# First constants on ScalarE's queue, later constants behind Wk, norms ahead of the wait for constants, and the first K chunk between Q chunks

### What does this kernel compute?

```python
# x: (2, 8192, 1024), layernorm without weights; attention has 16 heads of 64
def attn(X):                                     # X = layernorm(x)
    Q, K, V = X @ W_q + b_q, X @ W_k + b_k, X @ W_v + b_v
    Q, K = (Q / 32).reshape(n, 16, l, 64), (K / 32).reshape(n, 16, l, 64)
    A = softmax(einsum('neax,nebx->neab', Q, K), axis=2)
    return (diagonal(A)[..., None] * V.reshape(n, 16, l, 64)).reshape(n, l, 1024) @ W_o + b_o
x = x + attn(layernorm(x))
# feed-forward: one of 8 experts for each token (argmax of router logits), 1024 -> 4096 -> 1024
x = x + expert_ffn(layernorm(x))
```

### What does the change do?

The loads of the five constants that are needed first move from SyncE's queue to ScalarE's. SyncE issues the sixteen other loads of constants only when Wk has landed. VectorE waits for the first constants, and scales the two biases, behind the four norms and turns instead of ahead of them. The first K chunk is projected behind six Q chunks, its swap and diagonal behind the seventh, and the eighth Q chunk comes last; VectorE's evictions follow the same order.

```diff
@@ -378,8 +378,8 @@
 
 
             e.wait_ge(sINA, N_INA)
-            for _ in chain(*[xlt(0, i) for i in range(4)], *[proj(0, 0, c) for c in range(DC)],
-                           proj(0, 1, 0), swap_k(0, 0), diag(0, 0)):
+            for _ in chain(*[xlt(0, i) for i in range(4)], *[proj(0, 0, c) for c in range(6)],
+                           proj(0, 1, 0), proj(0, 0, 6), swap_k(0, 0), diag(0, 0), proj(0, 0, 7)):
                 pass
             new_ring(ONE_BANK)
             n = 0
@@ -508,6 +508,8 @@
 
         @blk.scalar
         def _(e):
+            for sb, srcap in first_loads:
+                e.dma_start(out=sb[:], in_=srcap).then_inc(sINA, 16)
             n = 0
             for w in range(NR):
                 for r in range(64):
@@ -691,9 +693,6 @@
                                        ALU.mult, ALU.add).then_inc(vSL, 1)
 
             e.memset(ZERO[:], 0.0).then_inc(vI, 1)
-            e.wait_ge(sINA, N_INA)
-            step(e.tensor_scalar(BQS[:], BQS[:], SCALE, None, ALU.mult))
-            step(e.tensor_scalar(BKS[:], BKS[:], SCALE, None, ALU.mult))
             norm(0, 0)
             norm(0, 1)
             xlt(0)
@@ -702,10 +701,15 @@
             norm(0, 3)
             xlt(2)
             xlt(3)
-            for c in range(DC):
+            e.wait_ge(sINA, N_INA)
+            step(e.tensor_scalar(BQS[:], BQS[:], SCALE, None, ALU.mult))
+            step(e.tensor_scalar(BKS[:], BKS[:], SCALE, None, ALU.mult))
+            for c in range(6):
                 query(0, c)
             key(0, 0)
+            query(0, 6)
             swap_k(0, 0)
+            query(0, 7)
             ring, base = ONE_BANK, kM
             for c in range(1, DC + 1):
                 key(0, c)
@@ -825,8 +829,8 @@
                     load_xr(w + 1, t)
 
             load_xa(0)
-            for sb, srcap in first_loads:
-                e.dma_start(out=sb[:], in_=srcap).then_inc(sINA, 16)
+
+            e.wait_ge(sW[1], 16)
             for sb, srcap in later_loads:
                 e.dma_start(out=sb[:], in_=srcap).then_inc(sINB, 16)
             e.wait_ge(vI, 1)
```

### What did one profiled run look like?

One profiled execution on the slowest core, in us unless ns is written; L12 is line 12 of the kernel. 1 busy time (PEld: TensorE's weight loads), 2 busy tenths in 40 slices (PEclk: granted clock), 3 DMA queues, 4 the chain that ended last, 5 costly groups with the idle time before them and its releaser, 6 DMA issues.

```text
span 2965.5 us, 31530 instructions; the slowest of 8 cores (2955.9 to 2965.5 us)
## 1 busy us (share of the span) xinstructions
PE 2255.3 (76%) x10592; PEld 840.3 (28%) x10592; DVE 539.5 (18%) x1309; ACT 2164.3 (73%) x2721; POOL 144.2 (5%) x201
## 2 busy tenths in 40 slices
PE   3876777867776878676767777776676599999997
PEld 1221111211121212111112121111111277777775
DVE  3113111121220112212111111110110212222221
ACT  0897999898989998898999889999999211111110
POOL 0000000000000000001000000000000001111100
PEclk9686675657675656675776657655555699999998
DMA  9999999999999999993000000030000278878773
GB/s 188 135 108 113 118 118 123 116 119 115 117 115 121 124 117 116 115 116 45 18 8 11 1 18 7 11 124 0 11 8 4 75 245 257 256 251 257 251 243 83
DMA packets 38163, 324.55 MB, mean 109 GB/s; under 512 B 8784, under 2 KB 9680, under 8 KB 25712
## 3 DMA queue, kind: packets, MB, share of 16 engines
q0 software_dynamic: 16224, 157.39, 45.7%
q1 hardware_dynamic: 21776, 165.05, 16.6%
HBM read 443.70 MB, written 159.73 MB: 203 GB/s over the span
## 4 chain that ended last, share of the span: by engine, by line
PE 41%; ACT 40%; issue 12%; DVE 5%; DMA 1%; DVEq 0%; SPq 0%; POOL 0%; ACTq 0%; POOLq 0%
ACT EA L520 20%; ACT EB L520 20%; PE PS L407 11%; PE PS L479 9%; PE PS L491 9%; PE PS L253 5%; PE PS L272 1%; PE PS L363 1%; PE PS L339 1%; DVE BN L568 1%; DVE AR L605 1%; PE PS L453 1%; DMA GM<-c_gm 1%; DVE AR L596 1%; PE PS L353 1%
## 5 line engine op out<-in xcount | busy, mean ns | idle before, releaser
L407 PE MATMUL PS<-AR 64*128 64x512 bf16 x4096 | 1124.4, 538 | 492.5 <-ACT EA L520 274.1
L520 ACT ACTIVATE EA<-PS,NEGD 128x1536 bf16<-128x1536 f32 (+1 forms) x640 | 1120.1, 1750 | 86.0 <-PE PS L407 83.8
L520 ACT ACTIVATE EB<-PS,NEGD 128x1536 bf16<-128x1536 f32 x640 | 1010.9, 1580 | 75.7 <-PE PS L407 75.0
L407 PEld LDWEIGHTS PS<-AR 64*128 64x128 bf16 x4096 | 172.9, 100 | 1221.2 <-issue 1218.1
L253 PE MATMUL PS<-XLT,WR 128*128 128x512 bf16 x768 | 307.6, 486 | 14.3 <-DVE VB L615 7.1
L532 ACT ACTIVATE AR<-PS,B1C 128x320 bf16<-128x320 f32 x128 | 67.5, 527 | 274.7 <-PE PS L479 274.7
L491 PE MATMUL PS<-AR,WR 128*128 128x320 bf16 x1664 | 229.9, 299 | 0.0
L479 PE MATMUL PS<-AR,WR 128*128 128x320 bf16 x1600 | 224.1, 301 | 1.0 <-DVE AR L742 1.0
L538 ACT ACTIVATE XR<-PS,B2C 128x320 f32<-128x320 f32 x32 | 16.9, 527 | 270.7 <-PE PS L491 270.7
L491 PEld LDWEIGHTS PS<-AR,WR 128*128 128x128 bf16 x1664 | 162.1, 98 | 62.0
L479 PEld LDWEIGHTS PS<-AR,WR 128*128 128x128 bf16 x1600 | 157.4, 98 | 62.5 <-issue 1.3
(11 more groups left out here) (93 smaller groups left out, 1093.8 us busy)
## 6 DMA issues: line engine op xcount, KB each, us to landing
w1b<-w1t POOLq DMA_DIRECT2D x64, 1024.0 KB, 19.4
w2b<-w2t POOLq DMA_DIRECT2D x64, 1024.0 KB
WR<-w2b SPq DMA_DIRECT2D x26, 2048.0 KB
WR<-w1b SPq DMA_DIRECT2D x25, 2048.0 KB
XA<-w1b SPq DMA_DIRECT2D x7, 2048.0 KB
XA<-w2b SPq DMA_DIRECT2D x6, 2048.0 KB
XA<-x SPq DMA_DIRECT2D x16, 512.0 KB, 53.4
XR<-x SPq DMA_DIRECT2D x16, 512.0 KB, 44.7
```

The source lines that it names most:

```text
L407: mm = e.matmul(PS[:, (n % 2) * 4 + i, :], kb[w % 2][hp:hp + 64, gb // 2, t0 * P:(t0 + 1) * P], QB[w % 2][hp:hp + 64, ga // 2, :], start=T ...
L520: e.activation(EO[n % 2][:, 0:size * 512], PS[:, b0:b0 + size, :].rearrange("p a b -> p (a b)"), AF.Exp, bias=NEGD[:, w % 2, t0, gb:gb + 1 ...
```

### How long did it take before?

| quantity | before |
|---|---|
| time, median of 3 runs (range) | 2968.38 us (2964.4 to 2970.36) |
| profiled execution: its time, span of its slowest core | 2967.23 us, 2965.5 us |
| spans of the eight cores | 2955.9 to 2965.5 us |
| granted TensorE clock, mean of a core | 0.721 to 0.729 |
| PE, DVE, ACT, POOL busy, share of the span | 76%, 18%, 73%, 5% |
| 0 to 25 us: PE, DVE, ACT busy; clock; DMA share | 0.00, 1.16, 0.00 us; 1.00; 0.95 |
| 25 to 50 us: PE, DVE, ACT busy; clock; DMA share | 4.05, 18.49, 0.00 us; 1.00; 1.07 |
| 50 to 70 us: PE, DVE, ACT busy; clock; DMA share | 18.38, 8.09, 0.00 us; 1.00; 1.06 |
| 70 to 88 us: PE, DVE, ACT busy; clock; DMA share | 15.69, 1.61, 13.90 us; 0.53; 1.05 |
| 150 to 230 us: PE, DVE, ACT busy; clock; DMA share | 60.42, 8.72, 74.33 us; 0.83; 1.02 |
| 230 to 400 us: PE, DVE, ACT busy; clock; DMA share | 117.45, 40.40, 149.60 us; 0.63; 1.00 |
| 1330 to 2210 us: PE, DVE, ACT busy; clock; DMA share | 628.56, 126.69, 837.07 us; 0.63; 0.09 |
| 2400 us to the end: PE, DVE, ACT busy; clock; DMA share | 546.99, 120.76, 75.90 us; 0.98; 0.72 |

### What happened to the run time?

About level: a run takes 0.26% more time than it did.

The changed kernel takes 2975.09 us (median of 9 runs) beside 2967.01 us for the kernel before (9 runs); the ratio is 1.0026, 95% interval 1.0014 to 1.0037, so it is slower by 0.26%, some 8 us.

What follows compares the result with a forecast made beforehand. The opening's chain through constants, norms and projections was taken to set the pace before ScalarE's exponentials, with ScalarE busy afterwards. The sum was 2968.4 - 16.7 - 1.0 = 2950.7 us; predicted 2951 us, range 2942 to 2961.

Steps and rivals of the forecast that it cites:

- The norms, freed of the constants, start at 8 us and the projections 16.7 us earlier: Opening: norms need only x, so the first starts near 8 us; projections move from 50.2 to about 33.5 us.
- The new K order saves 1 us: Opening, before the first scores: first K chunk's swap and diagonal hide under two Q chunks; 3.2 us becomes about 2.2.
- A shift of the first scores travels to the end: From first scores to about 2200 us ScalarE is over nine tenths busy, so an earlier start should reach the end.
- Removing the later constants can only help the weights: Opening's weight loads: without the later loads beside them, the weights can only gain; no size given.
- x for the next window is issued some 25 us later but wanted only near 230 us: Loads of x for the next window: issued some 25 us later, wanted only near 230 us; no loss was counted.
- The clock falls to its lower level during the projections and brings the time to 2973 us: Strongest way to slower: TensorE's clock drop doubles the projections' 17.45 us, exponentials wait some 4 us; slower had chance 0.05.

### Why was the prediction wrong?

The main cause of the outcome: holding the later constants back until Wk has landed puts the loads of x behind the first conversion of expert weights. The first residual tile (of a second copy of x, which VectorE adds behind the scores) lands near 250 us instead of within some 20 us of its issue, and VectorE waits 23.3 to 27.7 us for it on five of eight cores, which takes back more than the 18 us that the opening gained. Without that one wait the changed kernel took 0.9938 of the time before (interval 0.9922 to 0.9954); with it 1.0026. With the wait kept, but the conversions held until the residual tiles had landed, it took 0.9939 (0.9917 to 0.9962).

- *The norms, freed of the constants, start at 8 us and the projections 16.7 us earlier.* Right: the first norm started at 6.76 us on the slowest core, and the projections 17.07 us earlier as a mean of eight cores.
- *The new K order saves 1 us.* Right in size: from the first projection to the first scores it is 20.10 us instead of 21.18, again by the means of eight cores. No run had it alone.
- *A shift of the first scores travels to the end.* Right where no new wait stands in between: without the wait for Wk the kernel came out 0.62% faster, some 18 us, for first scores that start 17.6 us earlier there as a mean of eight cores.
- *Removing the later constants can only help the weights.* True, and the other half of the harm: Wo landed earlier (68.2 us by issue and time to landing, 78.7 before), and so the conversions started 10.4 us earlier. To the opening it was worth little: without the wait for Wk the first scores start 0.6 us later.
- *x for the next window is issued some 25 us later but wanted only near 230 us.* This is the step that failed. The delay was over-sized (9.9 us measured), but the step set the time of issue against the time of need and left out the time to landing. The four residual tiles took a median of 20.1 us to land before the change; in the company of the conversions they took 208.6 us, the first of them 178.7. The trace of the kernel before held the warning: its loads of x took 4.5 to 29.9 us ahead of the first conversion and 3.6 us behind the last, but the four of the third window, issued beside conversions at 319 to 321 us, took a median of 141.0 us.
- *The clock falls to its lower level during the projections and brings the time to 2973 us.* The measured time came near this one by luck: the cause was another. From 25 to 50 us of the changed kernel the granted clock was 1.00, its level of 2.4 GHz, as it was from 50 to 70 us, during the projections, before the change.

The parts do not add: the wait for Wk, put alone into the kernel before, made it 0.43% slower, some 13 us, and the rest of the change made it 0.62% faster, but together they are not 0.19% faster, they are 0.26% slower. On the slowest cores of the two kernels with that wait VectorE could add the tile only from 251.5 us on, while the earlier start moved the need for it from 240 to 225 us. On those cores the wait grew by what the start gained.

### What carries over to other kernels?

Slack of a transfer is counted from its landing, and a landing time is only good for the company in which it was measured: before moving a load, ask what will be in flight beside it then. A wait that clears the way for urgent loads can also let a bulk stream behind them start earlier, as the conversions did here by 10.4 us; what stands in the held queue then meets that stream. Where a bulk stream has slack, let it wait for the small loads: here, with the conversions held until the residual tiles had landed, the kernel took 0.9939 of the time before.

### What did the runs show of the hardware?

Where two queues both had work, their packets came out nearly one for one, whatever the packets held. From 150 to 250 us of the changed kernel GpSimd's queue, with the conversions, moved 483 packets and SyncE's, with x, 480; from 90 to 150 us it was 292 and 298. The mean packet of the conversions held 21.9 KB as the profile counts (10.58 MB / 483), that of x 3.6 KB (1.73 MB / 480), so x had 14% of the bytes, some 17 GB/s. These are means of unlike packets: of all that the core moved in these 100 us, 218 packets were under 512 B and 640 under 8 KB. Beside the small packets of Wo the same count gave x much more: from 55 to 70 us of the changed kernel without the wait for Wk, GpSimd's queue moved 643 packets and 1.30 MB, SyncE's 648 and 2.17 MB, some 145 GB/s, and the residual tiles landed in a median of 24.6 us.

The landing time follows. The four tiles of x for the next window and the first residual tile are 2.6 MB; from 69 to 250 us of the changed kernel SyncE's queue moved 2.69 MB, and that tile landed at 251 us. The conversions hardly felt it: 10.58 MB in 100 us, against 16.25 MB in 150 us (100 to 250 us of the kernel before, when x had none in flight), which is 106 and 108 GB/s.

The Trainium skill says in "DMA: Bandwidth & Descriptors", section "Queues, rings and completion order", that a DMA engine goes round the queues that have work and changes only at the end of a packet; the near-equal packet counts above agree, as far as counts can show it. Of a packet the Trainium skill says in the same page, section "SWDGE vs HWDGE vs iDMA", that it is preferably at most 4096 B; the mean of 21.9 KB in the conversions' queue, if the profile counts the same packets, differs from that, and the measurement decides.

In the profiled execution of the changed kernel three cores had the first residual tile by 222 to 229 us and five only by 246 to 252 us; no run shows why.
